# Attention steps handled in twos, and final sums without GpSimd, in a three-layer perceiver block

### What is the reference?

```python
q = qdq(x) @ qdq(wq).T + bq                     # x after a layer norm
k, v = split(ctx @ wkv.T + bkv)
attn = softmax(einsum('bnhd,bmhd->bhnm', q, k) / sqrt(32))
o = einsum('bhnm,bmhd->bnhd', attn, v)
x = x + qdq(o) @ qdq(wp).T + bp
...
# spline layer: y = layer norm of x; 8 values of one of 64 slices get a delta
delta = (b + s * x_local) * output_scale[tile_idx]
out = zeros_like(xf).at[rows, tok_dims].set(delta)
x = x + (y + out)
```

### Which lines change?

Pairs of steps are handled together on TensorE: two scores, two transposes, two products with the values and two key projections stand next to each other, and the two half blocks of values follow. The scores of a pair fill both halves of both banks of `ps_s`, and one reduction of twice the size gives all their maxima. The transposed weights of even steps go to `ps_pt` and those of odd steps to `ps_k`, and the projected keys use the same two banks after the copies. The first product of a pair now follows its own transposes in the same pass of the loop; the second is done one pass later. `pT` has three buffers in place of two. VectorE takes the low part of the keys at the end of its step, no longer right after the maximum; ScalarE copies a block of values one pair later. Room in SBUF comes from putting `diag` into `near`. In the final sums GpSimd has no part: rows of tiles 4 to 7 are made on ScalarE, all sums are on VectorE, in the order 0, 1, 4, 2, 5, 3, 6, 7.

```diff
-    nmax = sb(pa, "nmax", [P, 2, 2])
+    nmax = sb(pa, "nmax", [P, 2, 2, 2])
-    pT = sb(pa, "pT", [P, 2, 2, 2 * P])
+    pT = sb(pa, "pT", [P, 3, 2, 2 * P])
...
     def key_bank(b, g):
-        return ps_pt[:].rearrange("p c i n -> p (c i n)")[:, 0:M] if b == 0 and g % 2 else ps_k[:, 0:M]
+        if b == 0:
+            return turned_bank(g % 2 ^ 1)[:, 0:M]
+        return turned_bank(g % 2)[:, 0:M]
+
+    def pair_banks(p):
+        return (ps_kv if p == U // 2 - 1 else ps_s)[:].rearrange("q i (u m) -> q u i m", u=2)
     def score_banks(u):
-        return (ps_kv if u > LAST and (u - LAST) % 2 else ps_s)[:, :, 0:M]
+        return pair_banks(u // 2)[:, u % 2]
+    def turned_bank(v):
+        if v % 2 == 0:
+            return ps_pt[:].rearrange("p c i n -> p (c i n)")
+        return ps_k if v < LAST else ps_s[:, 1]
...
             elif b >= 1:
-                pe.wait_ge(s_klo, G * b + g)
+                if G * (b - 1) + g >= 2:
+                    pe.wait_ge(s_ptc, G * (b - 1) + g - 1)
+                else:
+                    pe.wait_ge(s_klo, G)
...
-            elif u >= 1:
+            elif u >= 2 and u % 2 == 0:
                 pe.wait_ge(s_exp, 2 * u)
...
+        def turn_weights(v):
+            pe.wait_ge(s_exp, 2 * v + 2)
+            if v < LAST:
+                pe.wait_ge(s_klo, min(U, v // 2 * 2 + 5 + v % 2))
+            elif v == U - 2 or v == U - 1:
+                pe.wait_ge(s_ptc, v - 1)
+            dst = turned_bank(v)
+            for c in range(2):
+                for i in range(2):
+                    at = (2 * c + i) * P
+                    ins = pe.transpose(dst[:, at:at + P], probs[:, v % 3, i, c * P:(c + 1) * P], ident[:])
+            ins.then_inc(s_pt, 1)
+        def weigh_values(v):
+            b, g = v // G, v % G
+            pe.wait_ge(s_ptc, v + 1)
+            pe.wait_ge(s_vsb, 2 * b + 2)
+            if g == 0 and b >= 2:
+                pe.wait_ge(s_on, b - 1)
+            ...
-        for u in range(U + 2):
+        for u in range(U + 4):
             b, g, t, step = u // G, u % G, u // 8, u % 8
+            if u % 2 == 0:
+                if u < U - 2:
+                    scores(u)
+                    scores(u + 1)
+                if 2 <= u <= U:
+                    turn_weights(u - 2)
+                    turn_weights(u - 1)
+                if u >= 4:
+                    weigh_values(u - 3)
+                if 2 <= u <= U:
+                    weigh_values(u - 2)
+                if u == LAST:
+                    scores(U - 2)
+                    scores(U - 1)
+            if u % 2 == 0 and b + 1 < B:
                 project_k(b + 1, g)
+                project_k(b + 1, g + 1)
+            if b + 1 < B:
                 project_v(b + 1, g // 2, g % 2)
...
         for u in range(U):
-            if u >= 1:
+            if u % 2 == 0 and u >= 2:
+                turned_weights(u - 1)
                 turned_weights(u)
+            if u % 2 == 0 and 2 <= u <= LAST:
+                value((u - 1) // G + 1, (u - 1) % G // 2)
-            if u <= LAST:
+            if u != U - 2:
                 exponentials(u)
+            if u == LAST + 1:
+                exponentials(u + 1)
-            if b + 1 < B:
+            if b + 1 < B and u % 2 == 0:
                 key_hi(b + 1, g)
-                if g % 2:
-                    value(b + 1, g // 2)
...
+            if b + 1 < B and u % 2:
+                key_hi(b + 1, g)
...
+        def maxima(p):
+            v.wait_ge(s_s, 2 * p + 2)
+            if p >= 2:
+                v.wait_ge(s_exp, 4 * p - 4)
+            v.tensor_reduce(nmax[:, p % 2], pair_banks(p), X, ALU.max, negate=True).then_inc(s_max, 1)
...
-            if b + 1 < B:
-                key_lo(b + 1, g)
...
                 outputs_codes(p)
+            if b + 1 < B:
+                key_lo(b + 1, g)
...
-    ON_V, ON_A, ON_P = [0, 1, 2, 3], [4, 5], [6, 7]
+    ON_V, ON_A = [0, 1, 2, 3], [4, 5, 6, 7]
+    ORDER = [0, 1, 4, 2, 5, 3, 6, 7]
...
-        pool.wait_ge(s_delta, 1)
-        pool.wait_ge(s_xz, HT)
-        pool.wait_ge(s_xza, HT)
-        for t in ON_P:
-            pool_c.link(spline_rows(pool, t))
-            pool.tensor_tensor(res[:, t], y_o[:, t], x_sb[:, t], ALU.add).then_inc(s_res[t], 1)
...
-        for t in ON_V:
-            dve.link(spline_rows(v, t))
-            v.tensor_tensor(res[:, t], y_o[:, t], x_sb[:, t], ALU.add).then_inc(s_res[t], 1)
-        for i, t in enumerate(ON_A):
-            v.wait_ge(s_rows, SLICE * (i + 1))
+        for t in ORDER:
+            if t in ON_V:
+                dve.link(spline_rows(v, t))
+            else:
+                v.wait_ge(s_rows, SLICE * (ON_A.index(t) + 1))
             v.tensor_tensor(res[:, t], y_o[:, t], x_sb[:, t], ALU.add).then_inc(s_res[t], 1)
```

More of the change, by code:

```diff
@@ L224, in block_program @@
     dsgn = sb(pa, "dsgn", [P, KC])
-    diag = sb(pa, "diag", [P, KC, P])
+    diag = near.rearrange("p (c q) -> p c q", c=KC)
     w_max = sb(pa, "w_max", [P, 2, KC])
@@ L578, in scores @@
             pe.wait_ge(s_qd, 4 * (b + 1))
-            if u == LAST + 1:
+            if u == U - 2:
                 pe.wait_ge(s_klo, U)
                 pe.wait_ge(s_vsb, 2 * B)
-            elif u > LAST + 1:
-                pe.wait_ge(s_exp, 2 * u - 2)
-            elif u >= 1:
+                pe.wait_ge(s_ptc, LAST)
+            elif u >= 2 and u % 2 == 0:
                 pe.wait_ge(s_exp, 2 * u)
@@ L616, in attention_tensor @@
         project_q(0, range(3, 4))
-        for u in range(U + 2):
-            b, g, t, step = u // G, u % G, u // 8, u % 8
-            if u <= LAST:
[L620 to L650, removed]
@@ new lines, in weigh_values @@
+        def weigh_values(v):
[4 more added lines that the diff above has]
+                pe.wait_ge(s_on, b - 1)
+            for i in range(2):
+                for c in range(2):
+                    for j in range(2):
+                        r = slice(j * N, (j + 1) * N)
+                        q = slice(i * P + j * N, i * P + (j + 1) * N)
+                        w = slice(g * P + (2 * i + j) * DH, g * P + (2 * i + j + 1) * DH)
+                        ins = pe.matmul(ps_o[b % 2][r, w], pT[:, v % 3, c, q], v_sb[:, b % 2, c, w],
+                                        start=(c == 0), stop=(c == 1))
+            ins.then_inc(s_pv, 1)
@@ L708, in value @@
             act.wait_ge(s_vps, 2 * b + r + 1)
+            if b >= 2 and r == 0:
+                act.wait_ge(s_pv, G * (b - 1))
             nc.scalar.activation(v_sb[:, b % 2, r], ps_v, ACT.Copy).then_inc(s_vsb, 1)
@@ L791, in exponentials @@
         def exponentials(v):
-            act.wait_ge(s_max, v + 1)
+            act.wait_ge(s_max, v // 2 + 1)
             if v >= 3:
@@ L796, in exponentials @@
                 at = 2 * (v % G) + i
-                nc.scalar.activation(probs[:, v % 3, i], score_banks(v)[:, i], ACT.Exp, bias=nmax[:, v % 2, i:i + 1],
+                nc.scalar.activation(probs[:, v % 3, i], score_banks(v)[:, i], ACT.Exp, bias=nmax[:, v // 2 % 2, v % 2, i:i + 1],
                                      accum_out=sums[:, v // 8 % 2, v // G % 2, at:at + 1]).then_inc(s_exp, 1)
@@ L801, in turned_weights @@
             act.wait_ge(s_pt, u)
[L802 to L805, removed]
+            if u >= 4:
+                act.wait_ge(s_pv, u - 3)
+            nc.scalar.activation(pT[:, (u - 1) % 3].rearrange("p c n -> p (c n)"), turned_bank(u - 1),
+                                 ACT.Copy).then_inc(s_ptc, 1)
         def weights_high(c):
@@ L819, in attention_scalar @@
             b, g, t, step = u // G, u % G, u // 8, u % 8
-            if u >= 1:
+            if u % 2 == 0 and u >= 2:
+                turned_weights(u - 1)
                 turned_weights(u)
-            if step == 3 and t + 1 < T:
-                copy_x(t + 1)
+            if u % 2 == 0 and 2 <= u <= LAST:
+                value((u - 1) // G + 1, (u - 1) % G // 2)
             if u - 1 in WP_TURN:
@@ L835, in attention_scalar @@
                 nc.scalar.activation(sign_bc[:], ps_m[:], ACT.Copy).then_inc(s_bcc, 1)
-            if LAST <= u < U - 1:
-                exponentials(u + 1)
-            if b + 1 < B:
+            if step == 3 and t + 1 < T:
+                copy_x(t + 1)
+            if b + 1 < B and u % 2 == 0:
                 key_hi(b + 1, g)
-                if g % 2:
-                    value(b + 1, g // 2)
             if step == 4 and t + 1 < T:
@@ L860, in attention_scalar @@
                 norm(0)
+        turned_weights(U - 1)
         turned_weights(U)
@@ L1027, in attention_vector @@
             b, g, t, step = u // G, u % G, u // 8, u % 8
[L1028 to L1031, removed]
+            if u % 2 == 0 and u < U - 2:
+                maxima(u // 2)
+            if u == LAST + 1:
+                maxima(U // 2 - 1)
             p = t - 1
@@ L1615, in feed_forward_sync @@
                 sp.dma_start(table, a["table"]).then_inc(s_cl, 16)
```

(2 more changed lines are left out.)

### What does the profiler show before the change?

How to read it: one execution, slowest core, us unless ns; L and a number is a source line. 1 busy time by engine, 2 the same in 40 slices (tenths; PEclk the granted TensorE clock), 3 DMA queues, 4 the chain that set the end, 5 groups by cost and what they waited for, 6 DMA issues and landing times.

```text
span 821.0 us, 12635 instructions
## 1 busy us (share of the span) xinstructions
PE 716.3 (87%) x4746; PEld 574.0 (70%) x4746; DVE 528.2 (64%) x975; ACT 370.0 (45%) x812; POOL 364.2 (44%) x285
## 2 busy tenths in 40 slices
PE   0558887999999999999789998999999999999860
PEld 0447676787878777787577776788888788888630
DVE  6966677656565555545858777354434589666687
ACT  3543755656565656564635656312122233212231
POOL 6442478776767676422100004543534335355003
PEclk9978999999999999999579999999999999999955
DMA  9020000040000000000030002423232222310002
GB/s 346 7 103 26 1 28 27 26 181 27 27 26 28 26 27 28 1 2 1 28 128 0 1 1 74 146 81 115 78 115 77 92 79 99 116 39 1 1 1 103
DMA packets 11230, 47.49 MB, mean 58 GB/s; under 512 B 1889, under 2 KB 2209, under 8 KB 10657
## 3 DMA queue, kind: packets, MB, share of 16 engines
q1 hardware_dynamic: 11168, 46.68, 16.2%
HBM read 44.58 MB, written 2.10 MB: 57 GB/s over the span
## 4 chain that ended last, share of the span: by engine, by line
PE 63%; DVE 25%; ACT 7%; issue 4%; POOL 1%; DMA 1%; DVEq 0%; ACTq 0%
PE ps_qkv L149 9%; PE ps_qkv L150 9%; PE ps_qkv L151 9%; PE ps_kv L149 5%; PE ps_kv L150 4%; PE ps_kv L151 4%; PE ps_pt L632 3%; PE ps_s L590 3%; PE ps_o L647 3%; ACT probs L797 3%; DVE nmax L994 2%; ACT k_h L704 1%; DVE k_l L869 1%; DVE stat L176 1%; DVE o_n L1085 1%
## 5 line engine op out<-in xcount | busy, mean ns | idle before, releaser
L1204 POOL TENSOR_TENSOR parts<-raw,parts 128x1536 fp32r<-128x1536 f32 (+1 forms) x38 | 116.7, 3077 | 164.8 <-ACT parts L1198 164.8
L149 PE MATMUL ps_kv<-parts 128*128 128x256 f32 (+1 forms) x376 | 130.8, 348 | 0.0
L150 PE MATMUL ps_kv<-parts 128*128 128x256 f32 (+1 forms) x376 | 123.7, 329 | 0.0
L151 PE MATMUL ps_kv<-parts 128*128 128x256 f32 (+1 forms) x376 | 122.5, 326 | 0.0
L149 PE MATMUL ps_qkv<-yT_h,parts 128*128 128x512 f32 x256 | 101.7, 397 | 3.7 <-POOL parts L1204 3.4
L151 PE MATMUL ps_qkv<-yT_h,parts 128*128 128x512 f32 x256 | 101.3, 396 | 0.0
L150 PE MATMUL ps_qkv<-yT_l,parts 128*128 128x512 f32 x256 | 101.3, 396 | 0.0
L869 DVE SCALAR_TENSOR_TENSOR k_l<-ps_kv,bk,k_h 128x256 fp32r<-128x256 f32 x62 | 30.0, 484 | 107.5 <-ACT k_h L704 107.3
L1671 ACT ACTIVATE xf<-ps_qkv 128x512 f32<-128x512 f32 x32 | 19.0, 595 | 148.8 <-PE ps_qkv L151 148.8
L1725 DVE TENSOR_TENSOR z<-ps_qkv,xf 128x512 f32<-128x512 f32 x32 | 22.1, 691 | 97.8 <-PE ps_qkv L151 95.6
L797 ACT ACTIVATE probs<-ps_s,nmax 128x256 f32<-128x256 f32 x124 | 57.5, 470 | 46.5 <-DVE nmax L994 45.8
(11 more groups left out here) (392 smaller groups left out, 1651.5 us busy)
## 6 DMA issues: line engine op xcount, KB each, us to landing
raw<-in_wffn SPq DMA_DIRECT2D x32, 768.0 KB, 4.2
c_raw<-in_ctxT SPq DMA_DIRECT2D x16, 512.0 KB, 3.4
raw<-in_wqkvT SPq DMA_DIRECT2D x1, 3072.0 KB, 12.0
raw<-in_wkvT SPq DMA_DIRECT2D x4, 512.0 KB, 8.4
out<-raw SPq DMA_DIRECT2D x8, 256.0 KB, 2.2
x_sb<-in_x SPq DMA_DIRECT2D x1, 1536.0 KB, 12.5
raw<-in_wq SPq DMA_DIRECT2D x1, 1024.0 KB, 6.5
raw<-in_wp SPq DMA_DIRECT2D x1, 1024.0 KB, 4.6
```

The costliest lines, as they stand in the source:

```text
L149: nc.tensor.matmul(out_ap, ll, rh, start=start, stop=False)
L150: nc.tensor.matmul(out_ap, lh, rl, start=False, stop=False)
L151: return nc.tensor.matmul(out_ap, lh, rh, start=False, stop=stop)
L1204: ins = nc.gpsimd.tensor_tensor(f_l[:, n % NR, w], f_raw[:, n % NR, w], f32(f_h[:, n % NR, w]), ALU.subtract)
```

### How fast was the old version?

| | before |
|---|---|
| median of 3 runs | 822.33 us (821.64 to 822.33) |
| profiled execution | 822.77 us, span 821.0 us |
| PE busy | 716.3 us (87%), 4746 matmuls |
| DVE busy | 528.2 us (64%) |
| ACT busy | 370.0 us (45%) |
| POOL busy | 364.2 us (44%) |
| mean granted TensorE clock | 0.942 |

### Faster or slower?

Change in run time: -3.2%.

The kernel after takes 796.74 us (median of four runs, 792.24 to 799.93) against 822.33 us before: 25.6 us less, ratio 0.9675 with a 95% interval of 0.9611 to 0.9739. The prediction had 809.5 us with a range of 802 to 819 us: the direction held, and the gain was about twice the forecast.

A forecast was written before the change was run, and what follows sets the result against it. The prediction took TensorE to set the pace in the middle of the attention loop. Its terms summed as 822.3 - 14.5 - 4 + 7 - 1.5 = 809.3 us; it predicted 809.5 us, range 802 to 819 us.

The forecast's parts named there:

- Saving by adjacent kinds of matmul on TensorE: Attention loop: half of four changes of kind a step go, 0.25 us for each of some 58 steps, up to 14.5 us.
- The waits of the scores for exponentials: Attention loop: 15.8 us in 14 waits; a pair has about 8 us behind its scores, so about 4 us go.
- New waits of 7 us: Attention loop and start: products wait for copies of their own transposes, transposes for VectorE's late low part of keys; 7 us charged.
- The other half of the charge: Attention loop: a pair's first product waits for the copy of its own transposes, only two 0.59 us pieces in between.
- the way in which the kernel might have become slower: Attention loop: ScalarE copies late, first product waits 0.7 us in 30 pairs, 21 us, giving 827 us; slower has chance 0.10.
- Final sums: Kernel's end: without GpSimd, twelve VectorE operations of 0.69 us end near 815.6 us in place of 817.1 us, 1.5 us less.

### Why was the prediction right in direction and half the size?

The main cause of the measured 25.6 us is one that the forecast had booked as a cost: VectorE takes the low part of the keys at the end of its step and no longer right after the maximum. With this edit alone on the kernel before, the kernel took 807.36 us against 823.25 us, 15.9 us less; put back early in the kernel after, it took 827.43 us, 30.7 us more. Before, VectorE stood still for 107.3 us in 60 waits in front of this instruction, because ScalarE's high part of the same keys was not ready, and the work behind it in its program (output and weight quantising, the next maximum) stood still too. With the low part late alone this was 40.7 us, from 54 to 100 us VectorE did 38.03 us of work in place of 29.50 us, and ScalarE's exponentials waited 9.3 us for the maxima in place of 45.8 us. The size of this cause hangs on what stands beside it: pairs and new final sums without it took 827.43 us, 5.2 us more than before. The Trainium skill, page TensorE: Matmul & The Clock Gate, section "Architectural detail: the array is 16× 32×32, not 1× 128×128", says that VectorE's queue is strictly first in, first out. The trace agrees: 107.3 us of standing still in front of a single instruction fell to 40.7 us when this instruction was put behind the other work of its step.

Point by point:

- Saving by adjacent kinds of matmul on TensorE, put at 0.25 us a step and up to 14.5 us, all of it on the path: right as a mechanism and near in size, but not all on the path. With scores, transposes, products and keys of the kernel after alternating again, the kernel took 807.93 us, 11.2 us more than after, and TensorE's busy time over 42 steps in the middle was 211.42 us in place of 199.69 us, 0.28 us a step. That is 11.7 us less work, of which the stretch of 42 steps kept 6.7 us, as new waits took the rest; waits for the low part of the keys grew there from 2.6 to 8.4 us. The same page of the Trainium skill, section "Step-by-step: what each phase is for", explains that the drain of one matmul overlaps the fill of the next. The trace agrees: the key matmuls last 0.28 us each and start 0.12 us apart. That the first one behind another kind takes 0.32 us of the path is this trace's own number.
- The waits of the scores for exponentials, 15.8 us, of which 4 us were to go because a pair has more time behind its scores: wrong in cause and size. They went almost wholly, to 0.4 us, and the late low part alone, without pairs, took them to 1.1 us. VectorE came late to the maximum: with the late low part alone, the exponentials' own waits for the maxima fell from 45.8 to 9.3 us. The exponentials' own length, 470 ns before and 477 ns after, was not what held the scores up.
- New waits of 7 us, in part because VectorE takes the low part of the keys last: this is the step that failed. The waits exist, 18.0 us in 16, more than was charged, though not all by the new place: with the low part put back early they were still 6.7 us in 7. Those of 1.08 us in the middle of the loop follow ScalarE's high part of the keys, which comes late behind queries. But the same edit frees VectorE, and its sum is a gain of 15.9 us by itself. The forecast priced an instruction's new place only for the engine that waits for its result. It did not ask what VectorE had been waiting for at the old place, although VectorE's waits for ScalarE's high part, 107.3 us in 60 waits, are the largest entry in the list of waits of the attention loop before. The other half of the charge, products that wait for the copy of their own transposes, cost 1.0 us once, so that the way in which the kernel might have become slower, 21 us of such waits, did not come about.
- Final sums, 1.5 us: the mechanism was right, the size was not. From the deltas to the end of the last sum it took 1.7 us less, near the forecast, but the trace shows 3.0 us from the deltas to the end, also with this part alone on the kernel before (11.1 against 14.1 us). Two of VectorE's four multiplies took 1.75 us beside GpSimd's work (the first, which began 0.05 us ahead of GpSimd's, took 0.69 us), and all four 0.69 us without it; the Trainium skill, GPSIMD Engine Reference, section "8. Key points", says that the two share their SBUF interfaces and contend when VectorE has two inputs there, and the trace agrees. The sum left out the time behind the last sum: from the end of the last sum to the end of the execution 2.6 us in place of 3.9 us. The timing of this part alone, 821.0 against 822.28 us, has an interval that just reaches no difference.
- Not in the forecast's sum at all: the end of the attention loop. From the scores of step 60 to the second layer it took 23.22 us in place of 26.24 us, and 22.79 us with the late low part alone.
- Not in the forecast's sum either: before, TensorE stood still for the sign diagonals of VectorE in step 0, and the scores of step 2 started 6.6 us sooner in the kernel after. With the broadcast of the signs put one step later in the kernel before, the kernel took 820.29 us, 2.0 us less; it brought step 2 forward by 4.5 us and had lost all of that by step 10.

Put together: 15.9 us by the late low part, 3.5 us more with the later broadcast and the new final sums (803.9 us), 7.2 us more with the pairs (796.74 us). The parts were timed beside different runs of the kernel before (822.28, 822.33 and 823.25 us), so that they add up to within 1 us. This order is one of several: pairs without the late low part were no gain. The traces, taken from the scores of step 0 to the second layer, give 12.5 us for the late low part, 1.3 us more for the broadcast and 5.4 us more for the pairs; the final sums stand outside this stretch with 3.1 us. The pairs' part is the least certain of the three, as the intervals of the last two ratios (0.9719 to 0.9785 and 0.9611 to 0.9739) overlap; the 5.6 us that the traces show between steps 18 and 60 support it. Pairs without adjacency are no gain: 807.93 us against 803.9 us with no pairs, and 347.5 us against 345.0 us over the same stretch of the traces.

What stays open: why the early low part costs 30.7 us inside pairs and 15.9 us without them. The trace with pairs and the early low part shows VectorE standing still for 119.4 us in 51 waits, and TensorE waiting 18.7 us in 6 waits for output codes that VectorE had not yet made, 1.5 us once in the kernel after. This is the largest wait of TensorE there, but no run isolates what it counts for. ScalarE's new order of copies, keys and values came with the pairs and was not timed by itself either.

### What carries over to other kernels?

When an instruction moves in an engine's program, look up first what that engine waited for at the old place: the longest entry in the list of waits of an engine that is only 64% busy can set the time of the kernel, by way of what stands behind it in the same program. Here it paid to put the work that depends on a slow partner last in the step, and what others wait for first. Grouping matmuls of one kind was worth 0.28 us of TensorE's time a step here, but only as far as the other engines kept pace.

### What did the runs show of the hardware?

A long wait cost TensorE twice. In the kernel after, the second transposes of a pair waited 4.37 us for the low part of the keys, and TensorE was busy for 0.63 us of the 5 us from 127 to 132 us; the four transposes then took 1.09 us, where the first four had taken 0.66 us. The granted clock was 1.00 from 125 to 127 us (the level of 2.4 GHz) and 0.50 from 132 to 136 us (1.2 GHz). TensorE's timeline:

```profile
126.94 0.66 PE L639 MATMUL ps_pt<-ident,probs 128*128 128x128 f32 x4
131.96 1.09 PE L639 MATMUL ps_kv<-ident,probs 128*128 128x128 f32 x4 [4.37 <-DVE k_l L901]
```

The kernel after also scatters more than the one with alternating kinds: 792.24 to 799.93 us against 807.41 to 808.59 us. Its mean granted clock was 0.958 in the 792.24 us run and 0.947 in the 799.93 us run, so at least a part of the scatter goes with the clock. The start scatters too: in three profiles with the same code up to the attention loop TensorE's first matmul began at 27.09, 29.46 and 31.14 us.
